# Windowed attention on one core: transposed scores as one mixed and one high product per head pair, with mask and maxima as extra contraction rows

**Profiler page.** The page is one execution under the profiler, slowest core; times in us unless marked ns, Lnnn a source line. Parts: engine busy times, 40 slices in busy tenths (PEclk is TensorE's granted clock), DMA queues, the critical chain, the costliest instruction groups (busy, mean ns, idle before and its releaser), DMA issues.

```text
span 5340.8 us, 113776 instructions
## 1 busy us (share of the span) xinstructions
PE 4801.2 (90%) x36260; PEld 3046.9 (57%) x36260; DVE 3645.4 (68%) x8153; ACT 2127.9 (40%) x4280; POOL 1801.2 (34%) x2241
## 2 busy tenths in 40 slices
PE   4999999799699999879968999988997899998898
PEld 3467777344347777634434777763443477775444
DVE  3556666699555666679955566658994566665898
ACT  0345555322135555532213555552222355555222
POOL 0035556222004555522200455552210145554221
PEclk7999999899799999989979999999997999999999
DMA  3043332000114333200011333320001233332000
GB/s 132 12 88 70 76 65 60 25 28 24 45 24 86 68 78 64 69 11 24 24 45 39 81 68 75 63 62 11 24 25 44 47 81 71 75 62 54 20 24 21
DMA packets 631888, 276.20 MB, mean 52 GB/s; under 512 B 474164, under 2 KB 611376, under 8 KB 628400
## 3 DMA queue, kind: packets, MB, share of 16 engines
q1 hardware_dynamic: 631344, 269.36, 21.3%
HBM read 141.89 MB, written 72.50 MB: 40 GB/s over the span
## 4 chain that ended last, share of the span: by engine, by line
PE 61%; DVE 23%; issue 6%; ACT 3%; POOL 3%; DMA 2%; DVEq 1%; SPq 0%; POOLq 0%; ACTq 0%
DVE bank L1220 18%; PE bank L753 9%; PE bank L800 8%; PE bank L785 7%; PE bank L767 6%; PE bank L791 4%; PE bank L757 3%; PE bank L733 2%; PE bank L736 2%; PE bank L775 2%; PE bank L702 2%; PE bank L721 2%; PE bank L717 2%; PE bank L707 2%; POOL work L596 2%
## 5 line engine op out<-in xcount | busy, mean ns | idle before, releaser
L596 POOL TENSOR_TENSOR work<-work 100x512 f16<-100x512 f32 x836 | 966.7, 1156 | 1370.7 <-ACT work L1290 1160.1
L1220 DVE SCALAR_TENSOR_TENSOR bank<-keys,dw_w,bank 128x512 f32<-128x512 f32 (+2 forms) x1872 | 1280.1, 696 | 86.3 <-PE bank L898 29.5
L1088 DVE TENSOR_REDUCE mx<-bank 128x4 bf16<-128x400 f32 x836 | 476.6, 570 | 529.5 <-PE bank L736 508.2
L753 PE MATMUL bank<-room,work 128*100 128x256 f16 x5016 | 687.6, 273 | 0.0
L1289 ACT ACTIVATE work<-bank 100x512 f16<-100x512 f32 x836 | 499.4, 597 | 470.2 <-PE bank L757 470.2
L898 PE MATMUL bank<-keys,room 128*128 128x512 f32 (+2 forms) x1440 | 620.4, 564 | 14.1 <-POOL keys L551 7.5
L1395 ACT ACTIVATE room<-bank,hvec 128x512 f32<-128x512 f32 (+2 forms) x288 | 184.3, 640 | 1098.3 <-DVE bank L1220 1098.3
L800 PE MATMUL bank<-n,qkv_w 128*128 128x512 f16 x2352 | 576.9, 383 | 41.5 <-DVE n L1082 40.6
L753 PEld LDWEIGHTS bank<-room,work 128*100 128x100 f16 x5016 | 589.6, 131 | 0.1
L910 PE MATMUL bank<-room,keys 128*128 128x512 f32 (+2 forms) x1152 | 526.3, 583 | 57.9 <-ACT room L1395 53.2
L1103 DVE TENSOR_TENSOR work<-bank,rec 64x128 f32<-64x128 f32 x1672 | 482.6, 289 | 41.6 <-PE bank L775 1.0
(11 more groups left out here) (144 smaller groups left out, 6587.5 us busy)
## 6 DMA issues: line engine op xcount, KB each, us to landing
work<-vimg SPq DMA_DIRECT2D x836, 101.6 KB
vimg<-work SPq DMA_DIRECT2D x384, 130.0 KB, 2.5
room<-work SPq DMA_DIRECT2D x1024, 32.0 KB, 2.0
room<-work SPq DMA_DIRECT2D x576, 36.0 KB, 2.1
g<-x_dram SPq DMA_DIRECT2D x8, 2048.0 KB, 9.9
room<-x_dram SPq DMA_DIRECT2D x56, 256.0 KB, 3.1
out_dram<-room SPq DMA_DIRECT2D x56, 256.0 KB, 2.3
work<-c_halves SPq DMA_DIRECT2D x4, 1024.0 KB, 4.9
```

Of the source, the lines that this page charges most:

```text
L596: nc.gpsimd.tensor_tensor(ph[n % 2][:, 1], pb[n % 2], ph[n % 2][:, 0], ALU.subtract).then_inc(weights_low, 1)
L753: mm(bk[0:NK, t * 256:(t + 1) * 256], kk[:, s0 * CT + t, :], q[:, s1, t, blk.turn].rearrange("p h q -> p (h q)"), start=(t == 0 and m == 0 ...
L1088: v.tensor_reduce(mx[:, n % 2, 0:PAIRS], bank[n % 2][:, 0:4 * NK].rearrange("p (j n) -> p j n", j=PAIRS), AX_X, ALU.max).then_inc(max_done, 1)
L1220: v.scalar_tensor_tensor(sums, win, dw_w[:, m, k:k + 1], sums, ALU.mult, ALU.add).then_inc(tap_done, 1)
```

**Old kernel.**

- Time, median of 3 (lowest to highest): 5341.29 us (5340.84 to 5348.07)
- Profiled execution: own time / span: 5342.93 / 5340.8 us
- Busy share PE / PEld / DVE / ACT / POOL: 90% / 57% / 68% / 40% / 34%
- Chain that ended last, by engine: PE 61%, DVE 23%, issue 6%, ACT 3%, POOL 3%
- Key task's subtraction on DVE (L1114), 128x512: mean 694 ns
- GpSimd's subtraction (L596) / gather (L588): mean 1156 / 532 ns

**Task.**

```python
def _atrous_attn(q, k, v, num_heads, r):
    B, C, H, W = q.shape
    hd = C // num_heads
    scale = hd ** (-0.5)
    qh = q.reshape(B, num_heads, hd, H, W)
    kp = _unfold3(k, r).reshape(B, num_heads, hd, 9, H, W)
    attn = jax.nn.softmax(jnp.einsum('bnchw,bnckhw->bnkhw', qh, kp) * scale, axis=2)
    vp = _unfold3(v, r).reshape(B, num_heads, hd, 9, H, W)
    out = jnp.einsum('bnkhw,bnckhw->bnchw', attn, vp)
    return out.reshape(B, C, H, W).transpose(0, 2, 3, 1)
...
t1 = tx + _window_attn(n1, qkv1_w, proj1_w, proj1_b, NUM_HEADS, 1)
t2 = tx + _window_attn(n1, qkv2_w, proj2_w, proj2_b, NUM_HEADS, 2)
t3 = tx + _window_attn(n1, qkv3_w, proj3_w, proj3_b, NUM_HEADS, 3)
```

**Change tried.** The keys are stored as four planes, one per head pair, with a pair's high halves on its own 64 partitions and its low halves on the other 64. The queries come in two tiles: `qf` holds a pair's low halves against the key's high ones and the reverse, so one 128-row product gives both mixed terms; `qe` holds high halves on 64 rows, then 16 rows that spell the mask by row and column, then 4 rows for the maxima, against `kw`, a copy of the high keys with matching constant rows. The rough scores use the first 96 rows of the same operands. The mask and maxima products are gone. ScalarE copies the turned maxima (in place of VectorE) over all four pairs of `qe`; VectorE copies the gathered high keys into `kw`; key tasks are halved in two steps of 64 partitions; the turned maxima lie in the score bank; the query tasks move one block earlier, and of the 16 transfers of a strip 12 wait for the second one.

```diff
@@ -122,8 +122,8 @@
     slots = {st.index: {} for st in STRIPS}
     for st in STRIPS:
         if st.index + 1 < len(STRIPS):
-            slots[st.index][1] = [Task("q", STRIPS[st.index + 1].r, st.index + 1, 0)]
-            slots[st.index][2] = [Task("q", STRIPS[st.index + 1].r, st.index + 1, 1)]
+            slots[st.index][0] = [Task("q", STRIPS[st.index + 1].r, st.index + 1, 0)]
+            slots[st.index][1] = [Task("q", STRIPS[st.index + 1].r, st.index + 1, 1)]
     for r in (2, 3):
 
         old = by_r[r - 1]
...
@@ -133,10 +133,10 @@
             keys += [(last + 1, Task("k", r, c, t)) for t in range(CT)]
         values = [Task("v", r, c, t) for c in range(NCH) for t in range(2)]
         for st in old + by_r[r]:
-            free = [i for i in (5, 6, 7, 3, 0) if i not in slots[st.index]]
+            free = [i for i in (5, 6, 7, 3, 2) if i not in slots[st.index]]
             if values:
                 many = 2 if r == 3 or st.index > by_r[r - 1][1].index else 4
-                for i in ([i for i in (0, 3, 5, 6) if i in free])[:many]:
+                for i in ([i for i in (2, 3, 5, 6) if i in free])[:many]:
                     if values:
                         slots[st.index][i] = [values.pop(0)]
                         free.remove(i)
...
@@ -180,6 +180,10 @@
 NV = 7
 NKB = 6
 
+MAXROW = 96
+MAX_SCALE = 2.0 ** -15
+FAR = 57344.0
+
 
 def last_key(blk):
 
...
+        room = sb("room", [P, 2 * 2 * PAIRS * NBMAX * 2 * NQ // 2])
+        work = sb("work", [P, NV * VROW + 2 * 2 * VROW + 2 * 512 + 2 * 512 + 2 * PAIRS * HD + 2 * CHUNK + 2 * NKB * PAIRS * NK // 2 + CT * NBMAX * NQ])
+
+
+
+        QW = PAIRS * NBMAX * 2 * NQ // 2
+        qe = [room[:, 2 * i * QW:(2 * i + 1) * QW].bitcast(F16).rearrange("p (j i n) -> p j i n", j=PAIRS, i=NBMAX) for i in range(2)]
+        qf = [room[:, (2 * i + 1) * QW:(2 * i + 2) * QW].bitcast(F16).rearrange("p (j h i q) -> p j h i q", j=PAIRS, h=2, i=NBMAX) for i in range(2)]
         o = 0
         vb = [work[0:NK, o + i * VROW:o + (i + 1) * VROW].bitcast(F16).rearrange("p (s j c) -> p s j c", s=2, j=PAIRS) for i in range(NV)]
         o += NV * VROW
...
-
-        qs = [work[:, o + t * NBMAX * NQ:o + (t + 1) * NBMAX * NQ].bitcast(F16).rearrange("p (s i q) -> p s i q", s=2, i=NBMAX) for t in range(CT)]
+
+        KBW = PAIRS * NK // 2
+        kb, kw = [[work[:, o + (s * NKB + i) * KBW:o + (s * NKB + i + 1) * KBW].bitcast(F16).rearrange("p (j n) -> p j n", j=PAIRS) for i in range(NKB)]
+                  for s in range(2)]
+        o += 2 * NKB * KBW
+
...
@@ -474,11 +484,17 @@
                     sp.wait_ge(qd_zero, b + 1 + START)
                 else:
                     sp.wait_ge(st_ready, nth(b, STRIPS[task.at - 2].blocks[-1].index + 1))
-                n = len(STRIPS[task.at].blocks)
-                for h in range(4):
-                    hp = slice(HD * h, HD * h + HD)
-                    for s in range(2):
-                        sp.dma_start(qd[task.at % 2][hp, s, task.part, 0:n, h, :], qs[task.part][hp, s, 0:n, :]).then_inc(q_in[task.part], 16)
+                n, i, t = len(STRIPS[task.at].blocks), task.at % 2, task.part
+                for u in range(2):
+                    for h in range(2):
+                        a = 64 * u + HD * h
+                        sp.dma_start(qe[i][HD * h:HD * h + HD, 2 * t + u, 0:n, h * NQ:(h + 1) * NQ], qs[a:a + HD, t, 0, 0:n, :]).then_inc(q_in[t], 16)
+                if t:
+                    for u in range(2):
+                        for h in range(2):
+                            for s in range(2):
+                                a, to = 64 * u + HD * h, 64 * (u ^ s ^ 1) + HD * h
+                                sp.dma_start(qf[i][to:to + HD, u:PAIRS:2, h, 0:n, :], qs[a:a + HD, :, s, 0:n, :]).then_inc(q_in[t], 16)
 
             def values_in(b, blk):
 
...
@@ -505,6 +521,10 @@
                 sp.wait_ge(out_sent, b * (TAIL_STRIPS * CT * 16) + START)
                 for dst, src in ((pool_w, wpool), (t4_w, wtrans[:, 8:10, :]), (conv_w, wconv), (t0_w, wtrans[:, 0:2, :])):
                     sp.dma_start(dst, src).then_inc(pw_in, 16)
+
+                sp.wait_ge(qd_zero, b + 1 + START)
+                for i in range(2):
+                    sp.dma_start(qe[i][64:80].rearrange("p j i n -> p (j i) n"), hot[64:80, :].unsqueeze(1).to_broadcast([16, PAIRS * NBMAX, P])).then_inc(hot_in, 16)
 
                 for task in BEFORE:
                     if task.kind == "v":
...
@@ -724,37 +744,33 @@
             def scores(b, blk):
 
                 n, t_ = blk.index, blk.strip.index
-                q, kk, bk = qd[t_ % 2], kb[n % NKB], bank[n % 2]
+                q, bk = qe[t_ % 2], bank[n % 2]
                 if blk.turn == 0:
                     for t in range(CT):
-                        pe.wait_ge(q_in[t], (strips_before(b, t_) + 1) * 128 + START)
-                pe.wait_ge(kb_in, nth(b, n + 1))
-                pe.wait_ge(max_done, nth(b, max(n - 1, 0)))
-                mm(bk[:, 0:4 * NK], pair_b[:], mask_b[:], start=True, stop=False)
+                        pe.wait_ge(q_in[t], (strips_before(b, t_) + 1) * Q_DMAS[t] + START)
+                    if n == 0:
+                        pe.wait_ge(hot_in, (b + 1) * 32)
+                pe.wait_ge(kw_done, nth(b, n + 1))
+                pe.wait_ge(mt_copied, nth(b, max(n - 1, 0)))
                 for j in range(PAIRS):
-                    t, u = j // 2, j % 2
-                    last = mm(bk[:, j * NK:(j + 1) * NK], q[:, 0, t, blk.turn, 2 * u:2 * u + 2, :].rearrange("p h q -> p (h q)"),
-                              kk[:, t, :], start=False, stop=(j == PAIRS - 1))
+                    last = mm(bk[:, j * NK:(j + 1) * NK], q[0:MAXROW, j, blk.turn, :], kw[n % NKB][0:MAXROW, j, :], start=(j == 0), stop=(j == PAIRS - 1))
                 last.then_inc(s_ready, 1)
 
             def turn_max(b, n):
+
                 pe.wait_ge(max_done, nth(b, n + 1))
-                pe.wait_ge(at_copied, nth(b, max(n - 3, 0)))
-                pe.wait_ge(mt_copied, nth(b, n))
-                nc.tensor.transpose(bank[7][:, 128:128 + P // 2].bitcast(BF16), mx[:, n % 2, :], identb[:]).then_inc(mt_ready, 1)
+                nc.tensor.transpose(bank[n % 2][:, 448:448 + P // 2].bitcast(BF16), mx[:, n % 2, :], identb[:]).then_inc(mt_ready, 1)
 
             def scores_t(b, blk):
 
                 n, t_ = blk.index, blk.strip.index
-                q, kk, bk = qd[t_ % 2], kb[n % NKB], bank[4 + n % 2]
+                bk = bank[4 + n % 2]
                 pe.wait_ge(exp_done, nth(b, max(n - 1, 0)))
-                for t in range(CT):
-                    for m, (s0, s1) in enumerate([(0, 0), (0, 1), (1, 0)]):
-                        mm(bk[0:NK, t * 256:(t + 1) * 256], kk[:, s0 * CT + t, :], q[:, s1, t, blk.turn].rearrange("p h q -> p (h q)"),
-                           start=(t == 0 and m == 0), stop=False)
+                for j in range(PAIRS):
+                    mm(bk[0:NK, j * P:(j + 1) * P], kb[n % NKB][:, j, :], qf[t_ % 2][:, j, :, blk.turn, :], start=(j == 0), stop=False)
                 pe.wait_ge(mt_copied, nth(b, n + 1))
                 for j in range(PAIRS):
-                    last = mm(bk[0:NK, j * P:(j + 1) * P], left_b[:, j, :], right_b[:, n % 2, :], start=False, stop=(j == PAIRS - 1))
+                    last = mm(bk[0:NK, j * P:(j + 1) * P], kw[n % NKB][:, j, :], qe[t_ % 2][:, j, blk.turn, :], start=False, stop=(j == PAIRS - 1))
                 last.then_inc(st_ready, 1)
 
             def weigh(b, n):
@@ -770,7 +786,6 @@
 
             def turn_out(b, n):
                 pe.wait_ge(norm_done, nth(b, n + 1))
-                pe.wait_ge(mt_copied, nth(b, min(n + 4, NB)))
                 pe.wait_ge(at_copied, nth(b, n))
                 nc.tensor.transpose(bank[7][:, 0:P], an[:, n % 2].rearrange("p j c -> p (j c)"), ident).then_inc(at_ready, 1)
 
...
                     if n in PROJECT_BY_BLOCK:
                         for t in range(CT):
                             make(b, FIND["p", 0, PROJECT_BY_BLOCK[n], t])
@@ -818,8 +835,6 @@
                         turn_out(b, n - 5)
                     if 0 <= n - 2 < NB:
                         scores_t(b, BLOCKS[n - 2])
-                    if 0 <= n - 1 < NB:
-                        turn_max(b, n - 1)
                     for task in BY_BLOCK.get(n, []):
                         make(b, task)
                 for t in range(CT):
...
-            v.tensor_copy(pair_b[:], cc("pairI"))
-            v.tensor_copy(mask_b[:], cc("mask"))
-            v.tensor_copy(left_b[:].rearrange("p j n -> p (j n)"), cc("left")[0:96, :])
-            for i in range(2):
-                v.tensor_copy(right_b[:, i, :], cc("right")[0:96, :])
+            v.tensor_copy(hot[64:80, :], cc("hot")[64:80, :])
+            for i in range(NKB):
+                v.tensor_copy(kw[i][64:P].rearrange("p j n -> p (j n)"), cc("under")[64:P, :])
             link(v.tensor_tensor(tsum_w[:], tr_w[:, 2:4, :], tr_w[:, 4:6, :], ALU.add))
```

(114 more changed lines are left out.)

**Forecast.** TensorE was taken to set the pace, with SyncE's queue doing so in the third dilation. Expected: 0.4 us a block, 335 us, less some 35 us, giving 5,040 us; 4,880 to 5,200 us in 8 of 10 cases.

**Outcome.** The kernel now needs 2.1% more time.

The changed kernel takes 5459.54 us (median of 4 runs, 5445.91 to 5461.21) against 5341.91 us before: ratio 1.0212, 95% interval 1.0194 to 1.023. It is slower by 2.1%.

A forecast was written before the change was run, and what follows sets the result against it.

The forecast's parts named there:

- TensorE's saving: Attention blocks: no mask product and shorter transposed scores save TensorE about 0.61 us a block, 510 us over 836 blocks.
- The new loads: Per block: ScalarE's need rises from under 2 us to roughly 2.5 us; VectorE's lands near 2.5 us too.
- from the loads to the block: Attention blocks: of TensorE's 0.61 us saving, 0.4 us a block is kept, 335 us in all.
- The key passes: Key tasks become two half-height passes of 0.6 us each; before the first block they delay TensorE perhaps 10 us an image.
- The rival: Key copies colliding with GpSimd, with ScalarE's longer chain, hold blocks above 3.1 us: about 5,400 us; slower given 0.10.
- The query transfers: Third dilation: SyncE's 16 query transfers per strip, about 0.8 us each, should set about 2.1 us a block, not TensorE.
- 4,830 us of TensorE's saving alone: Whole kernel: the time if TensorE went on setting the pace and all 510 us were kept.

**Why the prediction was wrong.**

5,040 us was forecast, in a range of 4,880 to 5,200 us, and 5459.5 us was measured: slower, not faster.

**Main cause.** What the change puts on VectorE and ScalarE costs more than it takes from TensorE: TensorE now stands and waits for both. The largest parts are two, each measured by undoing it. One is the halving of each key task in two passes of 64 partitions: with whole passes of 128 partitions instead, the kernel took 5249.6 us, 210 us less. (Its halves lie in planes where the products do not look for them, and its exponentials take a 64 times smaller scale; the work and its order are the same.) The other is that VectorE's new key copies wait for GpSimd: with the same copies in the same place made by a reduction, which doesn't wait, it took 5314.3 us, 145 us less, and 0.5% less than the kernel before the change. With both undone it took 5150.2 us, 309 us less than the changed kernel and 3.6% less than the one before. The steps below depend on their order: the second alone is worth 145 us.

| kernel | us | step |
|---|---|---|
| changed | 5459.5 | |
| whole key passes | 5249.6 | -210 |
| and key copies that don't wait for GpSimd | 5150.2 | -99 |
| and no key copies at all | 5053.5 | -97 |
| and ScalarE's copy of the maxima 8 columns wide, not 512 | 4991.1 | -62 |

**TensorE's saving: right.** 0.61 us a block was forecast: the mask product gone and the transposed scores down to about 0.44 us. The trace shows 0.22 us for each of the two product groups, and the mask product is not there. With the added work of the other engines out of the way (the last row of the table) TensorE's busy time in an image's blocks is 496.74 us, 118.6 less than the 615.38 before: 0.57 us a block. In the changed kernel itself it fell by only 67 us (to 548.46), at a lower granted clock.

**The new loads: about right.** VectorE's need was put near 2.5 us a block and ScalarE's at roughly 2.5. The block stretch of an image shows 540.25 us of VectorE's work, 2.58 us for each of 209 blocks, and 479.93 us of ScalarE's, 2.30 us. VectorE's 2.58 holds 0.32 us of waits inside the key copies (268 us over 836 blocks); without them it is 2.26.

**The step that failed: from the loads to the block.** From needs near 2.5 us I expected 0.4 us saved a block. The blocks took 638.0 us an image, 3.05 us each, against 630.0 us before. Before, one engine was busy 97% of the stretch (TensorE, 615.38 of 635 us) and the others followed it; after, three stood at 74% to 85% and waited for each other in turn. Before its rough scores TensorE stood 214.2 us over the kernel, where before the change it stood 3.5 us ahead of the mask product that led them: 140.6 us ended with ScalarE's copy of the maxima and 67.9 with a key copy. It stood 151.0 us before the value products, 117.4 of them for VectorE's normalisation. Of TensorE's 0.61 us a block the forecast gave up 0.2 to the other engines; they took all of it. TensorE's rough scores of a block wait for the key copy, which stands ahead of the maxima in VectorE's order, and the copy waits for GpSimd. The changed kernel's timeline shows one such turn:

```profile
829.08 0.54 POOL L608 COPY work<-keys 128x400 f16<-128x400 f16 x1
...
829.65 1.41 DVE L1103 COPY work<-work 64x200 f16<-64x200 f16 x2 [0.82 <-POOL work L608]
...
829.83 1.16 POOL L616 TENSOR_TENSOR work<-work 100x512 f16<-100x512 f32 x1 [0.22 <-PE bank L783]
...
830.93 0.54 POOL L608 COPY work<-keys 128x400 f16<-128x400 f16 x1
831.08 0.57 DVE L1109 TENSOR_REDUCE mx<-bank 128x4 bf16<-128x400 f32 x1
831.11 0.35 PE L756 MATMUL bank<-work,room 96*128 96x100 f16 x4 [0.79 <-DVE work L1103]
```

VectorE first waits 0.82 us for the gather (829.08), then the two copies take 1.41 us in place of 0.42 (twice the median of 207 ns), and TensorE stands still for 0.79 us.

The section "Who interferes with whom" of the page SBUF — State Buffer in the Trainium skill says that a VectorE copy in a two-port mode and a GpSimd instruction share one pair of ports, and that the later one is blocked until the first ends. The trace agrees: a copy takes 207 ns at the median and 1,216 at most, and in a kernel whose copies have 8 elements a pair of them ends at 815.01 us, just after GpSimd's two instructions at 814.98.

The section "The perf-mode tier table" of the page VectorE: DVE Perf Modes in the Trainium skill gives `tensor_reduce` only the slowest of its modes, 1x, and a copy up to 4x. This fits the 354 ns of the reduction against the copy's 207.

**The key passes: mis-sized.** They were in the loads of ScalarE and VectorE, but a delay of TensorE was counted for them before the first block only, 10 us an image, entered as some 35 us in all. They cost 210 us, or 164 where the key copies do not wait for GpSimd. In this kernel a pass of 64 partitions takes as long as one of 128: on ScalarE 598 against 603 ns on average, on VectorE 691 against 694. So each of 192 key tasks holds ScalarE and VectorE about 1.3 us longer in all, and 210 us are 1.09 us for each task. Before the first block, where key and value tasks alternate, the key tasks always take the same one of two banks, and TensorE waits for it. Timeline of the changed kernel, two key tasks running (L815):

```profile
254.73 1.47 PE L815 MATMUL bank<-n,qkv_w 128*128 128x512 f16 x6 [1.13 <-DVE keys L1132]
...
256.23 1.21 ACT L1347 ACTIVATE keys<-bank 64x512 f16<-64x512 f32 x2 [1.83 <-PE bank L815]
257.47 1.40 DVE L1132 TENSOR_TENSOR keys<-bank,keys 64x512 f16<-64x512 f32 x2 [2.02 <-ACT keys L1347]
...
258.93 1.47 PE L815 MATMUL bank<-n,qkv_w 128*128 128x512 f16 x6 [1.42 <-DVE keys L1132]
```

Their distance is 4.20 us. In the kernel before it was 3.14 us:

```profile
252.28 1.46 PE L800 MATMUL bank<-n,qkv_w 128*128 128x512 f16 x6
...
255.42 1.46 PE L800 MATMUL bank<-n,qkv_w 128*128 128x512 f16 x6
```

That made 15.6 us an image. The tasks between the blocks, 32 of 48 an image, got no delay of their own, and they cost more: with whole passes the blocks took 605.8 us instead of 638.0, and the first one started 16.2 us earlier. TensorE's idle time says where: with whole passes the 73.1 us that it stood for the key subtractions before its projections shrink to under 1, its 214.2 us before the rough scores to 165.7, and its 151.0 us before the value products to 111.2. That is 161 of the 195 us between the two profiled executions.

**The rival: right in kind.** The prediction named the collision of the key copies with GpSimd as the strongest way to the other side, at about 5,400 us and blocks above 3.1 us; it got 0.10 and should have had far more. The copies waited 268 us in all (614.5 us busy, less 1,672 times the median of 207 ns). The prediction gave ScalarE's longer chain a part in it, and that holds too: TensorE stood 140.6 us for ScalarE's copy of the maxima, and cutting that copy gained 20 to 62 us where the key copies did not collide.

**The query transfers: no limit here.** SyncE's queue was to set about 2.1 us a block in the third dilation. It has 2% of the chain after the change, and the blocks there took 2.9 us (17 between 800 and 850 us). In the kernel of the table's last row they took 2.3 us (22 between 700 and 750 us), and SyncE had 5% of the chain. Neither reached 2.1 us, and how much the queue would then hold back stays open.

**TensorE's clock: lower too.** In the block stretch the granted clock went from 0.99 to 0.95 of the full 2.4 GHz. From 831 to 838 us, right after TensorE had stood 0.79 us for the key copy shown above and 0.25 us for the maxima, it was 0.76, so part of that time went at the lower level, 1.2 GHz. In the changed kernel's chain of waits the eight projection products (L800) there took 5.33 us, and eight such products 26 us earlier 3.63:

```profile
805.93 3.63 PE bank L800 x8
...
831.95 5.33 PE bank L800 x8
```

That the waits bring the lower clock on is not shown, and no run separates its cost from theirs. It does not explain the gain of the whole key passes: with them the profiled execution was granted 0.926 over the whole kernel, against 0.931 in the changed one, and was 195 us shorter.

**Open.** With the passes whole, the key copies gone and the maxima narrow, 4991 us remain some 160 us above the 4,830 us of TensorE's saving alone. Nearly all of it lies in the blocks: they take 540.5 us an image, and the saving alone would have made 502.5 of the 630.0. The clock (0.98 in its blocks), the order of the loop, the query transfers and GpSimd may share this; none was tried alone. GpSimd's subtraction alone has 20.7% of that kernel's chain between 700 and 835 us.

**What to carry to other kernels.**

When work moves off an engine that is 97% busy, add up what the others get and then ask who waits for whom: three engines at 80% that hand each block round in a fixed order can be slower than one at 97%. A short SBUF-to-SBUF copy on VectorE beside a busy GpSimd has to be priced at what it may wait, not at its median, above all when TensorE's next product hangs on it. Splitting an instruction of 128 partitions into two of 64 doubled its time here, on VectorE (691 ns each against 694) and on ScalarE (598 against 603).

**What the runs showed of the hardware that was not expected.**

- A slower form was the better one: the reduction over a dimension of length one takes 354 ns where the undisturbed copy takes 207, and with it the kernel was 145 us faster.
- The size of a copy matters little for what it waits. Cut from 200 to 8 elements it still took 353 ns on average in one kernel (against 166 at the median), and up to 1,169.
- Less work made the kernel slower: ScalarE's copy of the maxima fell from 590 to 169 ns, and the kernel went from 5459.5 to 5528.6 us. The key copies waited more for GpSimd (398 ns on average in place of 368), and the granted clock was lower (0.91 in place of 0.97 from 320 to 870 us); which of the two cost how much is not separated. Where the copies could not collide, the same cut made it faster (5150.2 to 5130.5 us).
